# A tile of the small attention in two of every three turns of a fused transformer kernel, instead of one in each of the first sixteen

## The chip, the cores and the metric

One core of a Trainium2 chip runs the whole program; the other cores do nothing for it. The metric is the device time of one execution in microseconds (us). PE is the matrix engine (TensorE; PEld is its weight load, which overlaps the matmuls), DVE is VectorE, ACT is ScalarE, POOL is GpSimd, and SP issues the DMAs. Each engine takes its own instructions in order, and they meet by semaphores.

## The reference

The input is `x` of 4 sequences x 512 tokens x 128 features. It is normalised once (`xn`), and two independent branches are added to `x`:

```python
xn = _layernorm(x, axis=-1)
x = x + attn(xn) + ffn(xn)
```

The first branch, the **small attention**, is one layer: a query projection, a 32-wide latent from which keys and values are made, a rotary turn, and then, for each token by itself, 16 heads of 8 features that attend to each other (a 16 x 16 table for a token), a softmax, the weighted values and an output projection. No token needs another token.

The second branch, the **local transformer**, has 6 layers. Each shifts half of the features by one token, makes queries and keys of 16 heads x 64 features, divides them by their norms, turns them by rotary tables, attends in windows of 32 tokens with a look at the window before, and adds the projected result; then comes a gated feed-forward layer on the shifted, layer-normalised tokens. All arithmetic is fp32.

## The kernel before

The 2048 tokens are 16 tiles of 128 (`TILES` = 4 to a sequence). The local transformer is cut into **units**: one unit is one sequence in one layer, so there are 6 x 4 = 24 units (`UNITS`), and unit u is layer u // 4, sequence u % 4. The program of each engine is a list of **turns** written out by hand, v = -1 to 24 (`run_turns`, L246). In turn v the kernel mainly works on the four tiles of unit v, while the feed-forward part of unit v-1 and the projections of the first tiles of unit v+1 run beside them. A step's argument `off` is the tile, counted from the unit's first (4 and 5 are the first two tiles of the next unit).

The order of each engine's work in a turn stands in its `turn(k)`: PE at L561, ACT at L778, DVE at L1121, POOL at L1286, SP at L315. No scheduler decides anything.

The steps of the local transformer that the text speaks of, on PE: `proj` (L393, queries and keys of a tile), `to_features` (L416, transposes), `token_major` (L402), `local_scores` (L440 the mask, L446 the 128 short score matmuls of a tile), `probs_to_keys` (L462), `weigh_tokens` (L478), `attention_out` (L493), `to_tokens` (L519), `normed_to_features` (L529), `widen` (L545) and `narrow` (L557) of the feed-forward part. On DVE: `rotate` (L1007, L1009), `squared_norms` (L1016), `score_maxima` (L1042), `shift_scores` (L1052), `sum_probs` (L1062), `middle` (L1077), `norm_tokens` (L1096), `gated` (L1110), `finish` (L1118). On POOL: `join` (L1261), `scale` (L1271), `divide` (L1281), and `tables` (L1246), which makes a layer's rotary tables in the last turn of the layer before it (v = 3, 7, 11, 15, 19). In these turns SP also loads the next layer's projection weights (`load_qk`, L273), once the last projection of the old layer is done.

The small attention rides along, one tile in a turn. Whether a turn has one is `Turn.at`, the number of the tile or None:

```python
self.at = v - 1 if 1 <= v <= B * TILES else None
```

A tile goes through PE, ACT, DVE and POOL in one turn: ACT copies the tile (L649), PE makes the latent (L355), ACT adds its bias (L654), PE makes query, key and value (L361, L362), DVE adds biases and turns (L909 to L931), POOL multiplies all pairs of heads (L1230), DVE reduces, takes the maxima and shifts (L938 to L953), ACT does the exponential (L659), POOL multiplies by the values (L1239), DVE sums, inverts, reduces and divides (L961 to L983), PE transposes (L369), ACT copies (L664), PE projects (L376) and DVE stores (L991). The PSUM banks 6 and 7 of the local scores are lent to it, so `local_scores` of tiles 0, 2 and 3 of the same turn waits for its steps `a_bias`, `ot_ready` and `acc_done` (L428 to L432).

The last turn with tiles is 23. After it only turn 24 remains, the feed-forward part of the last unit, and then the sum of the branches (L1200), the transposes to tokens (L637) and the stores.

Of the kernel before, what the change touches and what calls it, by code (L numbers as in the profile page):

```python
# [28 lines left out]
P = 128  # L29
# [39 lines left out]
UNITS = L * B  # L69


class Turn:

    def __init__(self, v):
        self.v = v
        self.at = v - 1 if 1 <= v <= B * TILES else None

    def unit(self, off):
        u = self.v + off
# [26 lines left out]
def program(nc, x, avec, abias, wq, wdown, wup, wout, wqks, wvt, wo, w1, w2, fvec, qks, cst, atab, ftab, out):  # L106
    ctx = ExitStack()
    with ctx:
# [229 lines left out]
        def _(pe):  # L338
# [11 lines left out]
            def latent(k):  # L350
                if k.at is None:
                    return
                pe.wait_ge(S["xcur_ready"], k.v)
                scores_read(pe, k.count(0))
                mm(ps[0:AL, 6, 0:P], wdn_s[:, :], xcur[:, :], start=True, stop=True).then_inc(S["lat_full"], 1)  # L355

            def attention_qkv(k):
                if k.at is None:
                    return
                pe.wait_ge(S["lat_ready"], k.v)  # L360
                mm(ps[:, 6, P:2 * P], xcur[:, :], wq_s[:, :], start=True, stop=True)  # L361
                mm(ps[:, 6, 2 * P:4 * P], lat[:, :], wup_s[:, :], start=True, stop=True).then_inc(S["a_full"], 1)  # L362

            def heads_to_features(k):
                if k.at is None:
                    return
                pe.wait_ge(S["a_o"], k.v)
                scores_read(pe, k.count(2))
                tr(ps[:, 6, 0:P], on[:, :], ident).then_inc(S["ot_full"], 1)  # L369

            def attention_project(k):
                if k.at is None:
                    return
                pe.wait_ge(S["ot_ready"], k.v)
# [44 lines left out]
            def local_scores(k, off, half):  # L419


                if k.tile(off) is None:
                    return
                v, t = k.v, off
                if half == 0:
                    wait(pe, S["sc_used"], k.count(off))
                    if t == 0 and k.at is not None:
                        pe.wait_ge(S["a_bias"], v)  # L428
                    if t == 2 and k.at is not None:
                        pe.wait_ge(S["ot_ready"], v)  # L430
# [211 lines left out]
        def _(act):  # L642
# [3 lines left out]

            def take_tile(k):
                if k.at is not None:
                    fn(xcur[:, :], accT[:, bass.ts(k.v - 1, P)], ACT.Copy).then_inc(S["xcur_ready"], 1)  # L649

            def latent(k):
                if k.at is not None:
                    act.wait_ge(S["lat_full"], k.v)
                    fn(lat[:, :], ps[0:AL, 6, 0:P], ACT.Identity, bias=avs[0:AL, A_BDOWN:A_BDOWN + 1]).then_inc(S["lat_ready"], 1)  # L654

            def attention_exp(k):
                if k.at is not None:
                    act.wait_ge(S["a_sub"], k.v)
                    fn(att[:, :, :], att[:, :, :], ACT.Exp, scale=float(AD) ** -0.5).then_inc(S["a_exp"], 1)  # L659

            def heads_to_features(k):
                if k.at is not None:
                    act.wait_ge(S["ot_full"], k.v)
                    fn(oT[:, :], ps[:, 6, 0:P], ACT.Copy).then_inc(S["ot_ready"], 1)  # L664


# [177 lines left out]
        def _(dve):  # L844
# [60 lines left out]
            def attention_bias(k):  # L905
                if k.at is None:
                    return
                dve.wait_ge(S["a_full"], k.v)
                nc.vector.tensor_tensor(qkv[:, :], ps[:, 6, P:4 * P], abb[:, :], ALU.add).then_inc(S["a_bias"], 1)  # L909

            def attention_turn(k):

                if k.at is None:
                    return
                dve.wait_ge(S["a_bias"], k.v)
# [10 lines left out]
            def attention_rotate(k):  # L926

                if k.at is None:
                    return
                dve.wait_ge(S["a_turned"], k.v)  # L930
                nc.vector.tensor_tensor(rqk[:, :], rqk[:, :], rsin[:, :], ALU.add).then_inc(S["a_rot"], 1)  # L931

            def attention_scores(k):

                if k.at is None:
                    return
                dve.wait_ge(S["a_qk"], k.v)
                nc.vector.tensor_reduce(att[:, :, :].rearrange("p h g -> p (h g)"),  # L938
                                        prod[:, :].rearrange("p (n d) -> p n d", d=AD), AXX, ALU.add).then_inc(S["a_scores"], 1)

            def attention_max(k):

                if k.at is None:
                    return
                dve.wait_ge(S["a_scores"], k.v)
                nc.vector.tensor_reduce(am[:, 0, :], att[:, :, :], AXX, ALU.max, negate=True).then_inc(S["a_max"], 1)

            def attention_shift(k):

                if k.at is None:  # L950
                    return
                dve.wait_ge(S["a_max"], k.v)
                nc.vector.tensor_tensor(att[:, :, :], att[:, :, :], am[:, 0, :].unsqueeze(2).to_broadcast([P, AH, AH]),  # L953
                                        ALU.add).then_inc(S["a_sub"], 1)

            def attention_sums(k):

                if k.at is None:
                    return
                dve.wait_ge(S["a_exp"], k.v)  # L960
                nc.vector.tensor_reduce(am[:, 1, :], att[:, :, :], AXX, ALU.add).then_inc(S["a_sums"], 1)  # L961

            def attention_inverse(k):

                if k.at is None:
                    return
                dve.wait_ge(S["a_sums"], k.v)
                nc.vector.reciprocal(am[:, 2, :], am[:, 1, :]).then_inc(S["a_inverse"], 1)

            def attention_weigh(k):  # L970

                if k.at is None:
                    return
                dve.wait_ge(S["a_pv"], k.v)
                nc.vector.tensor_reduce(oraw[:, :], prod[:, :].rearrange("p (n g) -> p n g", g=AH), AXX, ALU.add).then_inc(S["a_weighed"], 1)

            def attention_divide(k):

                if k.at is None:
                    return  # L980
                dve.wait_ge(S["a_weighed"], k.v)
                dve.wait_ge(S["a_inverse"], k.v)
                nc.vector.tensor_tensor(on[:, :].rearrange("p (h d) -> p h d", d=AD), oraw[:, :].rearrange("p (h d) -> p h d", d=AD),  # L983
                                        am[:, 2, :].unsqueeze(2).to_broadcast([P, AH, AD]), ALU.mult).then_inc(S["a_o"], 1)

            def attention_store(k):

                if k.at is None:
                    return
                dve.wait_ge(S["at_full"], k.v)  # L990
                nc.vector.tensor_scalar(accT[:, bass.ts(k.v - 1, P)], ps[:, 7, 0:P], avs[:, A_BOUT:A_BOUT + 1], None,  # L991
                                        ALU.add).then_inc(S["acc_done"], 1)


# [214 lines left out]
        def _(pool):  # L1209
# [13 lines left out]
            def attention_products(k):  # L1223

                if k.at is None:
                    return
                pool.wait_ge(S["a_rot"], k.v)
# [4 lines left out]
            def attention_values(k):  # L1232

                if k.at is None:
                    return
                pool.wait_ge(S["a_exp"], k.v)
# [153 lines left out]
```

## Time and profile before

| | us |
|---|---|
| median of 3 runs (lowest to highest) | 1729.28 (1727.89 to 1729.67) |
| the profiled execution's own time | 1725.37 |
| its span, first to last instruction | 1723.6 |
| busy time of PE / DVE / POOL / ACT in it | 1624.1 / 1503.6 / 1154.1 / 1050.1 |

The profiled execution is one of its own beside the three; 1.77 us of its time lie outside the span. The busy time of an engine is the time in which at least one of its instructions runs. Where the profile shows idle time of an engine, it names the instruction whose end released it ("issue" where nothing that it shows held the engine).

### The profile page before, as it was taken

The numbers are of one execution on the slowest core, as the hardware profiler recorded it, in microseconds if no ns is written. First come the engines' busy times: TensorE is split into PE (matmuls) and PEld (weight loads), VectorE is DVE, ScalarE is ACT, GpSimd is POOL, SyncE is SP. The second block draws the span as 40 slices with busy tenths as digits, with TensorE's granted clock in tenths as the row PEclk, the third lists the DMA queues.
The fourth block names the chain that finished last, engine by engine and source line by source line (L and its number), as shares of the span: only waits on it lengthen the run. The fifth ranks groups of instructions, "written<-read, shape, count | busy, mean of one in ns | idle before, by whom it ended". The sixth has DMA issues, their size and how long they took to land.

```text
span 1723.6 us, 45905 instructions
## 1 busy us (share of the span) xinstructions
PE 1624.1 (94%) x18944; PEld 943.6 (55%) x18944; DVE 1503.6 (87%) x3017; ACT 1050.1 (61%) x1816; POOL 1154.1 (67%) x544
## 2 busy tenths in 40 slices
PE   2789999999999999999999999999999999999985
PEld 1555555565555555655555555556555555555552
DVE  5799999999999999999989999999788787798742
ACT  1556566576575665765756657557567566576551
POOL 1687877867777768678766787687566665665620
PEclk8899999999999999999999999999999999999988
DMA  4210101111101011011020110111110100101101
GB/s 119 50 23 4 25 6 48 25 40 25 25 2 50 18 43 31 2 25 25 29 50 17 23 26 2 53 25 39 25 25 2 50 14 13 38 4 23 25 2 49
DMA packets 74511, 48.31 MB, mean 28 GB/s; under 512 B 5920, under 2 KB 71616, under 8 KB 73536
## 3 DMA queue, kind: packets, MB, share of 16 engines
q1 hardware_dynamic: 74304, 45.38, 10.7%
q8 instruction: 151, 2.47, 0.6%
q14 instruction: 56, 0.46, 0.1%
HBM read 19.93 MB, written 1.05 MB: 12 GB/s over the span
## 4 chain that ended last, share of the span: by engine, by line
PE 74%; DVE 15%; POOL 4%; issue 4%; DMA 1%; ACT 1%; POOLq 0%; DVEq 0%; SPq 0%
PE banks L493 18%; PE banks L393 16%; PE banks L478 9%; PE banks L416 8%; PE banks L545 8%; PE banks L446 5%; PE banks L462 4%; PE banks L557 4%; DVE sm L1052 2%; DVE ss L1016 2%; DVE negm L1042 2%; POOL rot L1261 2%; DVE ms L1009 1%; DVE prob_sum L1062 1%; PE banks L440 1%
## 5 line engine op out<-in xcount | busy, mean ns | idle before, releaser
L1271 POOL TENSOR_TENSOR rot<-rot,ny 128x1024 f32<-128x1024 f32 x192 | 365.4, 1905 | 315.8 <-DVE ny L872 308.9
L1261 POOL TENSOR_TENSOR rot<-rot,ms 128x1024 f32<-128x1024 f32 x192 | 454.3, 2368 | 15.8 <-DVE ms L1009 15.7
L393 PE MATMUL banks<-wqk,xsa 128*128 128x512 f32 x768 | 403.1, 618 | 16.0 <-DMA wqk<-in_wqks 13.8
L493 PE MATMUL banks<-yT,mh 128*128 128x512 f32 x768 | 347.4, 596 | 0.0
L690 ACT ACTIVATE sq<-banks 128x512 f32<-128x512 f32 x384 | 226.5, 598 | 129.0 <-PE banks L393 127.3
L735 ACT ACTIVATE yT<-banks 128x512 f32<-128x512 f32 x384 | 215.3, 594 | 145.4 <-PE banks L478 143.8
L1007 DVE TENSOR_TENSOR rot<-banks,tab 128x512 f32<-128x512 f32 x384 | 259.7, 676 | 27.1 <-ACT sq L690 26.7
L1281 POOL TENSOR_TENSOR pn<-sm,rinv 128x1024 f32<-128x1024 f32 x96 | 182.8, 1904 | 126.0 <-DVE rinv L1069 125.9
L1009 DVE TENSOR_TENSOR ms<-banks,tab 128x512 f32<-128x512 f32 x384 | 261.9, 682 | 0.3 <-POOL rot L1261 0.2
L416 PEld LDWEIGHTS banks<-consts,rot 128*128 128x128 f32 x1536 | 181.0, 142 | 130.1 <-issue 84.0
L1016 DVE TENSOR_REDUCE ss<-sq 128x16 f32<-128x1024 f32 x192 | 231.9, 1211 | 18.0 <-ACT sq L690 18.0
L493 PEld LDWEIGHTS banks<-yT,mh 128*128 128x128 f32 x768 | 143.1, 191 | 176.3 <-issue 176.3
L416 PE MATMUL banks<-consts,rot 128*128 128x128 f32 x1536 | 218.4, 277 | 19.2 <-POOL rot L1271 15.0
L478 PE MATMUL banks<-pT,x_win 64*128 64x256 f32 x1536 | 224.3, 405 | 3.6 <-issue 1.7
L478 PEld LDWEIGHTS banks<-pT,x_win 64*128 64x128 f32 x1536 | 139.9, 187 | 109.0 <-issue 80.1
L393 PEld LDWEIGHTS banks<-wqk,xsa 128*128 128x128 f32 x768 | 126.0, 193 | 109.2 <-issue 85.8
L711 ACT ACTIVATE kT<-banks 128x512 f32<-128x512 f32 x192 | 106.5, 593 | 125.0 <-PE banks L416 124.9
L711 ACT ACTIVATE qT<-banks 128x512 f32<-128x512 f32 x192 | 111.9, 597 | 96.7 <-PE banks L416 96.7
L446 PE MATMUL banks<-kT,qT 64*32 64x64 f32 x12288 | 150.9, 225 | 9.2 <-issue 9.1
L446 PEld LDWEIGHTS banks<-kT,qT 64*32 64x32 f32 x12288 | 129.4, 105 | 45.9 <-issue 45.9
L1042 DVE TENSOR_REDUCE negm<-banks 128x16 f32<-128x1024 f32 x96 | 117.1, 1220 | 31.5 <-PE banks L446 31.5
L545 PE MATMUL banks<-xn,w_s 128*128 128x512 f32 (+1 forms) x288 | 135.9, 609 | 9.3 <-DVE sm L1052 8.3
(110 smaller groups left out, 1950.5 us busy)
## 6 DMA issues: line engine op xcount, KB each, us to landing
x_win<-x_tok SPq DMA_DIRECT2D x144, 128.0 KB, 2.6
wqk<-in_wqks SPq DMA_DIRECT2D x6, 1024.0 KB, 5.5
wv_s<-in_wvt SPq DMA_DIRECT2D x6, 512.0 KB, 4.3
wo_s<-in_wo SPq DMA_DIRECT2D x6, 512.0 KB, 5.5
x_win<-x_tok SPq DMA_DIRECT2D x48, 64.0 KB, 2.1
x_win<-x_tok SPq DMA_DIRECT2D x48, 48.0 KB, 2.1
w_s<-in_w SPq DMA_DIRECT2D x6, 341.0 KB, 3.1
w_s<-in_w SPq DMA_DIRECT2D x6, 192.0 KB, 3.0
```

Of the source, the lines that this page charges most:

```text
L393: mm(ps[:, (g * 4 + n) % 3, :], xsa[:, c:c + P], wqk[:, n * 512:(n + 1) * 512], start=True, stop=True).then_inc(S["qk_full"], 1)
L416: last = tr(bank[:, j * P:(j + 1) * P], r[:, c * P:(c + 1) * P], ident)
L446: last = mm(ps[W * i:W * i + W, 6 + e, p * 2 * W:(p + 1) * 2 * W], qT[64 * e:64 * e + 64, t % 2, p, W * i:W * i + W], kT[64 * e:64 * e + 6 ...
L478: last = mm(bank[:, i * 256:(i + 1) * 256], x_win[rows, t, w, :], pT[rows, :, W * w:W * w + W], start=True, stop=True)
L493: last = mm(ps[:, 7, :], mh[:, e, p, :], yT[:, e, p, :], start=(n == 0), stop=(n == 2 * PAIRS - 1))
L545: mm(bank[0:m, :], w1_s[:, c0:c0 + m], xnT, start=True, stop=True).then_inc(full, 1)
L690: fn(sq[:, heads, half], ps[:, (g * 4 + n) % 3, :].rearrange("p (h e) -> p h e", e=E // 2), ACT.Square).then_inc(S["sq_ready"], 1)
L1007: nc.vector.tensor_tensor(rot[:, t % 2, heads, here:here + E // 2], src, table(0, here), ALU.mult)
L1009: nc.vector.tensor_tensor(ms[:, heads, there:there + E // 2], src, table(1, there), ALU.mult).then_inc(S["prod_ready"], 1)
L1016: nc.vector.tensor_reduce(ss[:, s * H:(s + 1) * H], sq[:, s * H:(s + 1) * H, :], AXX, ALU.add).then_inc(S["ss_ready"], 1)
L1261: g.tensor_tensor(rot[:, off % 2, heads, :], rot[:, off % 2, heads, :], ms[:, heads, :], ALU.add).then_inc(S["join_done"], 1)
L1271: g.tensor_tensor(rot[:, off % 2, heads, :], rot[:, off % 2, heads, :], ny[:, off % 2, heads].unsqueeze(2).to_broadcast([P, H, E]), ALU.mu ...
```

## The change

The sixteen tiles are no longer in turns 1 to 16, but in the turns 1 to 23 that 3 does not divide: 1, 2, 4, 5, 7, 8, 10, 11, 13, 14, 16, 17, 19, 20, 22, 23. The waits of the small attention, which counted turns, count tiles now. The place of its steps within a turn is the same, and so are all instructions.

```diff
+ATTENTION_TURNS = [v for v in range(1, UNITS) if v % 3]
+assert len(ATTENTION_TURNS) == B * TILES
+
+
 class Turn:
 
     def __init__(self, v):
         self.v = v
-        self.at = v - 1 if 1 <= v <= B * TILES else None
+        self.at = ATTENTION_TURNS.index(v) if v in ATTENTION_TURNS else None
...
             def latent(k):
                 if k.at is None:
                     return
-                pe.wait_ge(S["xcur_ready"], k.v)
+                pe.wait_ge(S["xcur_ready"], k.at + 1)
                 scores_read(pe, k.count(0))
...
                     if t == 3 and k.at is not None:
-                        pe.wait_ge(S["acc_done"], v)
+                        pe.wait_ge(S["acc_done"], k.at + 1)
...
             def take_tile(k):
                 if k.at is not None:
-                    fn(xcur[:, :], accT[:, bass.ts(k.v - 1, P)], ACT.Copy).then_inc(S["xcur_ready"], 1)
+                    fn(xcur[:, :], accT[:, bass.ts(k.at, P)], ACT.Copy).then_inc(S["xcur_ready"], 1)
```

Every other wait of the small attention is changed in the same way (`k.v` to `k.at + 1`). Lines of the changed kernel are 4 further down from L355 on.

The order of PE at the head of turn 3, before. L355 makes the latent, L361 and L362 query, key and value; the short score matmuls L446 are those of the unit's first tile.

```order
L478 MATMUL banks<-pT,x_win 128x256 x4
L355 MATMUL banks<-xcur,wdn_s 32x128
L393 MATMUL banks<-wqk,xsa 128x512
L416 MATMUL banks<-consts,rot 128x128 x8
L361 MATMUL banks<-wq_s,xcur 128x128
L362 MATMUL banks<-wup_s,lat 128x256
L462 MATMUL banks<-consts,pn 128x128 x4
L402 MATMUL banks<-consts,xsa 128x128 x4
L462 MATMUL banks<-consts,pn 128x128 x4
L440 MATMUL banks<-maskb,rowb 128x512 x2
L446 MATMUL banks<-kT,qT 32x64 x64
```

The same place in the changed kernel:

```order
L482 MATMUL banks<-pT,x_win 128x256 x4
L397 MATMUL banks<-wqk,xsa 128x512
L420 MATMUL banks<-consts,rot 128x128 x8
L466 MATMUL banks<-consts,pn 128x128 x4
L406 MATMUL banks<-consts,xsa 128x128 x4
L466 MATMUL banks<-consts,pn 128x128 x4
L444 MATMUL banks<-maskb,rowb 128x512 x2
L450 MATMUL banks<-kT,qT 32x64 x64
```

The three matmuls of the small attention are gone from here, and nothing stands in their place; the same holds for its steps on the other engines, and for the turns 6, 9, 12 and 15.

The order of PE at the head of turn 23 in the changed kernel, the last turn with tiles:

```order
L482 MATMUL banks<-pT,x_win 128x256 x4
L359 MATMUL banks<-xcur,wdn_s 32x128
L397 MATMUL banks<-wqk,xsa 128x512
L420 MATMUL banks<-consts,rot 128x128 x8
L365 MATMUL banks<-wq_s,xcur 128x128
L366 MATMUL banks<-wup_s,lat 128x256
L466 MATMUL banks<-consts,pn 128x128 x4
```

Here, and in the turns 17, 19, 20 and 22, the three matmuls are new; the two of L373 and L380 (before: L369, L376) follow later in the turn.

## Rows read from the trace of the kernel before

**Rows 1.** Page, parts 1, 3 (queue: packets, MB, share) and 4 (chain by engine).

```profile
PE 1624.1 (94%) x18944; PEld 943.6 (55%) x18944; DVE 1503.6 (87%) x3017; ACT 1050.1 (61%) x1816; POOL 1154.1 (67%) x544
...
q8 instruction: 151, 2.47, 0.6%
...
PE 74%; DVE 15%; POOL 4%; issue 4%; DMA 1%; ACT 1%; POOLq 0%; DVEq 0%; SPq 0%
```

**Rows 2.** Busy time by turn: stretches from one first score maximum (L1042) to the next.

```profile
core 0: us, PE busy (x) PEld busy (x) DVE busy (x) ACT busy (x) POOL busy (x), PEclk, DMA share, GB/s
...
113.90:180.90 67.00, 66.32 (x785) 38.57 (x787) 64.22 (x128) 43.55 (x76) 50.39 (x23) 1.00 0.08 17
...
316.60:385.20 68.60, 68.60 (x817) 40.29 (x817) 63.68 (x127) 45.45 (x80) 50.22 (x23) 1.00 0.16 40
...
661.10:729.00 67.90, 66.79 (x785) 38.63 (x785) 64.70 (x128) 43.59 (x76) 48.52 (x23) 1.00 0.08 17
...
1210.80:1275.80 65.00, 64.58 (x775) 37.49 (x775) 55.37 (x114) 42.40 (x72) 41.36 (x21) 1.00 0.08 17
...
1411.00:1478.00 67.00, 67.00 (x808) 39.27 (x808) 55.44 (x114) 44.33 (x76) 41.28 (x21) 1.00 0.11 25
1478.00:1542.60 64.60, 64.53 (x776) 37.42 (x778) 55.29 (x114) 42.27 (x72) 41.31 (x21) 1.00 0.08 17
```

**Rows 3.** Groups by line, PE in the small attention: busy us, mean ns | idle before.

```profile
L362 PE MATMUL banks<-wup_s,lat 32*128 32x256 f32 x32 | 11.1, 426 | 0.0
...
L355 PE MATMUL banks<-xcur,wdn_s 128*32 128x128 f32 x32 | 6.5, 285 | 0.0
L361 PE MATMUL banks<-wq_s,xcur 128*128 128x128 f32 x32 | 6.2, 275 | 0.0
L376 PE MATMUL banks<-oT,wout_s 128*128 128x128 f32 x32 | 6.1, 274 | 0.0
...
L369 PE MATMUL banks<-consts,on 128*128 128x128 f32 x16 | 4.4, 272 | 0.0
```

**Rows 4.** Waits of PE: total us, times, longest us.

```profile
PE banks L416 <- POOL rot L1271: 15.0, 8, 4.8
...
PE banks L446 <- issue: 9.1, 12, 1.6
PE banks L545 <- DVE sm L1052: 8.3, 13, 1.4
PE banks L529 <- DVE xn L1096: 6.3, 3, 4.8
PE banks L416 <- issue: 4.2, 2, 2.3
```

**Rows 5.** The same windows view: from the last turn's first score maximum to the end.

```profile
1609.00:1657.00 48.00, 46.74 (x438) 26.25 (x436) 35.83 (x81) 28.12 (x46) 24.44 (x13) 1.00 0.10 23
1657.00:1723.60 66.60, 43.24 (x261) 23.66 (x260) 16.82 (x36) 14.74 (x23) 3.78 (x2) 0.81 0.12 32
```

**Rows 6.** Timeline of PE, turn 23: start us, us, engine, line, work [idle before <-releaser].

```profile
1667.06 1.85 PE L462 MATMUL banks<-consts,pn 128*128 128x128 f32 x8 [1.98 <-POOL pn L1281]
```

**Rows 7.** Timeline of PE in turn 7.

```profile
559.07 0.65 PE L529 MATMUL banks<-consts,xn 128*128 128x128 f32 x4 [0.72 <-DVE xn L1096]
...
562.19 1.10 PE L545 MATMUL banks<-xn,w_s 128*128 128x512 f32 x2 [1.39 <-DVE sm L1052]
```

**Rows 8.** Timeline of PE in turn 3.

```profile
279.02 0.60 PE L416 MATMUL banks<-consts,rot 128*128 128x128 f32 x4 [1.88 <-issue]
279.45 1.88 PE L393 MATMUL banks<-wqk,xsa 128*128 128x512 f32 x4
```

**Rows 9.** Timeline of PE in turn 19.

```profile
1373.06 1.20 PE L416 MATMUL banks<-consts,rot 128*128 128x128 f32 x7 [2.27 <-issue]
1374.05 3.40 PE L393 MATMUL banks<-wqk,xsa 128*128 128x512 f32 x4
```

**Rows 10.** Windows view of the 3.4 us from the end of that stall on.

```profile
1373.68:1377.09 3.41, 3.41 (x8) 1.38 (x6) 3.41 (x8) 1.75 (x3) 1.90 (x1) 0.50 0.02 5
```

More of the change, by code:

```diff
@@ L359, in attention_qkv @@
                     return
-                pe.wait_ge(S["lat_ready"], k.v)
+                pe.wait_ge(S["lat_ready"], k.at + 1)
                 mm(ps[:, 6, P:2 * P], xcur[:, :], wq_s[:, :], start=True, stop=True)
@@ L366, in heads_to_features @@
                     return
-                pe.wait_ge(S["a_o"], k.v)
+                pe.wait_ge(S["a_o"], k.at + 1)
                 scores_read(pe, k.count(2))
@@ L373, in attention_project @@
                     return
-                pe.wait_ge(S["ot_ready"], k.v)
+                pe.wait_ge(S["ot_ready"], k.at + 1)
                 pe.wait_ge(S["gate0_read"], k.v)
@@ L427, in local_scores @@
                     if t == 0 and k.at is not None:
-                        pe.wait_ge(S["a_bias"], v)
+                        pe.wait_ge(S["a_bias"], k.at + 1)
                     if t == 2 and k.at is not None:
-                        pe.wait_ge(S["ot_ready"], v)
+                        pe.wait_ge(S["ot_ready"], k.at + 1)
                     if t == 3 and k.at is not None:
-                        pe.wait_ge(S["acc_done"], v)
+                        pe.wait_ge(S["acc_done"], k.at + 1)
                     if t == 1 and k.unit(-1):
@@ L648, in take_tile @@
                 if k.at is not None:
-                    fn(xcur[:, :], accT[:, bass.ts(k.v - 1, P)], ACT.Copy).then_inc(S["xcur_ready"], 1)
+                    fn(xcur[:, :], accT[:, bass.ts(k.at, P)], ACT.Copy).then_inc(S["xcur_ready"], 1)
             def latent(k):
                 if k.at is not None:
-                    act.wait_ge(S["lat_full"], k.v)
+                    act.wait_ge(S["lat_full"], k.at + 1)
                     fn(lat[:, :], ps[0:AL, 6, 0:P], ACT.Identity, bias=avs[0:AL, A_BDOWN:A_BDOWN + 1]).then_inc(S["lat_ready"], 1)
@@ L657, in attention_exp @@
                 if k.at is not None:
-                    act.wait_ge(S["a_sub"], k.v)
+                    act.wait_ge(S["a_sub"], k.at + 1)
                     fn(att[:, :, :], att[:, :, :], ACT.Exp, scale=float(AD) ** -0.5).then_inc(S["a_exp"], 1)
@@ L662, in heads_to_features @@
                 if k.at is not None:
-                    act.wait_ge(S["ot_full"], k.v)
+                    act.wait_ge(S["ot_full"], k.at + 1)
                     fn(oT[:, :], ps[:, 6, 0:P], ACT.Copy).then_inc(S["ot_ready"], 1)
@@ L907, in attention_bias @@
                     return
-                dve.wait_ge(S["a_full"], k.v)
+                dve.wait_ge(S["a_full"], k.at + 1)
                 nc.vector.tensor_tensor(qkv[:, :], ps[:, 6, P:4 * P], abb[:, :], ALU.add).then_inc(S["a_bias"], 1)
@@ L914, in attention_turn @@
                     return
-                dve.wait_ge(S["a_bias"], k.v)
+                dve.wait_ge(S["a_bias"], k.at + 1)
                 def heads(a):
@@ L929, in attention_rotate @@
                     return
-                dve.wait_ge(S["a_turned"], k.v)
+                dve.wait_ge(S["a_turned"], k.at + 1)
                 nc.vector.tensor_tensor(rqk[:, :], rqk[:, :], rsin[:, :], ALU.add).then_inc(S["a_rot"], 1)
@@ L936, in attention_scores @@
                     return
-                dve.wait_ge(S["a_qk"], k.v)
+                dve.wait_ge(S["a_qk"], k.at + 1)
                 nc.vector.tensor_reduce(att[:, :, :].rearrange("p h g -> p (h g)"),
@@ L944, in attention_max @@
                     return
-                dve.wait_ge(S["a_scores"], k.v)
+                dve.wait_ge(S["a_scores"], k.at + 1)
                 nc.vector.tensor_reduce(am[:, 0, :], att[:, :, :], AXX, ALU.max, negate=True).then_inc(S["a_max"], 1)
@@ L951, in attention_shift @@
                     return
-                dve.wait_ge(S["a_max"], k.v)
+                dve.wait_ge(S["a_max"], k.at + 1)
                 nc.vector.tensor_tensor(att[:, :, :], att[:, :, :], am[:, 0, :].unsqueeze(2).to_broadcast([P, AH, AH]),
@@ L959, in attention_sums @@
                     return
-                dve.wait_ge(S["a_exp"], k.v)
+                dve.wait_ge(S["a_exp"], k.at + 1)
                 nc.vector.tensor_reduce(am[:, 1, :], att[:, :, :], AXX, ALU.add).then_inc(S["a_sums"], 1)
@@ L966, in attention_inverse @@
                     return
-                dve.wait_ge(S["a_sums"], k.v)
+                dve.wait_ge(S["a_sums"], k.at + 1)
                 nc.vector.reciprocal(am[:, 2, :], am[:, 1, :]).then_inc(S["a_inverse"], 1)
@@ L973, in attention_weigh @@
                     return
-                dve.wait_ge(S["a_pv"], k.v)
+                dve.wait_ge(S["a_pv"], k.at + 1)
                 nc.vector.tensor_reduce(oraw[:, :], prod[:, :].rearrange("p (n g) -> p n g", g=AH), AXX, ALU.add).then_inc(S["a_weighed"], 1)
@@ L980, in attention_divide @@
                     return
-                dve.wait_ge(S["a_weighed"], k.v)
-                dve.wait_ge(S["a_inverse"], k.v)
+                dve.wait_ge(S["a_weighed"], k.at + 1)
+                dve.wait_ge(S["a_inverse"], k.at + 1)
                 nc.vector.tensor_tensor(on[:, :].rearrange("p (h d) -> p h d", d=AD), oraw[:, :].rearrange("p (h d) -> p h d", d=AD),
@@ L989, in attention_store @@
                     return
-                dve.wait_ge(S["at_full"], k.v)
-                nc.vector.tensor_scalar(accT[:, bass.ts(k.v - 1, P)], ps[:, 7, 0:P], avs[:, A_BOUT:A_BOUT + 1], None,
+                dve.wait_ge(S["at_full"], k.at + 1)
+                nc.vector.tensor_scalar(accT[:, bass.ts(k.at, P)], ps[:, 7, 0:P], avs[:, A_BOUT:A_BOUT + 1], None,
                                         ALU.add).then_inc(S["acc_done"], 1)
@@ L1226, in attention_products @@
                     return
-                pool.wait_ge(S["a_rot"], k.v)
+                pool.wait_ge(S["a_rot"], k.at + 1)
                 q = rqk[:, 0:P].rearrange("p (h d) -> p h d", d=AD).unsqueeze(2).to_broadcast([P, AH, AH, AD])
@@ L1235, in attention_values @@
                     return
-                pool.wait_ge(S["a_exp"], k.v)
+                pool.wait_ge(S["a_exp"], k.at + 1)
                 probs = att[:, :, :].unsqueeze(2).to_broadcast([P, AH, AD, AH])
```

## Prediction

> **What bounds the kernel now.** I first read the busy shares of the page: PE is busy for 94% of the span, DVE for 87%, and the chain that ended last lies on PE for 74% [rows 1]. A share over the whole run mixes turns with and without a tile, so the next view is the busy time by turn [rows 2]. A stretch there runs from the first score maximum of a turn to that of the next: it has the middle and the end of its own turn and the head of the next, so it holds one whole tile of the small attention if both turns have one. The stretch of turn 1 has a tile: 67.0 us, PE busy 66.32, DVE 64.22, POOL 50.39. The stretch of turn 21 has none: 64.6 us, PE 64.53, DVE 55.29, POOL 41.31. So PE is the bound in both kinds: it idles for 0.1 us without a tile and for 0.7 us with one. DVE has 2.8 us of air in the one and 9.3 us in the other, and POOL far more. What a tile adds to DVE (64.22 - 55.29 = 8.9 us) and to POOL (9.1 us) is nearly all covered by PE; what it adds to PE is not.
>
> **The price of a tile.** On PE it is five matmuls. Their groups hold 11.1, 6.5, 6.2, 6.1 and 4.4 us for sixteen tiles [rows 3]: 34.3 / 16 = 2.14 us each. Three pairs of stretches at the same place in a layer say the same from outside [rows 2]: turn 1 against 21 is 67.0 - 64.6 = 2.4 us, turn 4 against 20 (first turn of a layer) 68.6 - 67.0 = 1.6 us, turn 9 against 17 67.9 - 65.0 = 2.9 us. Their mean is 2.3 us. I take 2.2 us for a tile in the middle of the run, with bounds of 1.6 and 2.9 us.
>
> **The change, part by part.**
>
> 1. Five tiles leave: the turns 3, 6, 9, 12 and 15 lose one. -5 x 2.2 = -11.0 us.
>
> 2. Four of them go to the turns 17, 19, 20 and 22, which have none. These turns are as full on PE as the others, with idle times of 0.4, 0.0 and 0.1 us in the stretches of 17, 20 and 21 [rows 2], so nothing there takes the five matmuls for free: +4 x 2.2 = +8.8 us. The places also match: counted within a layer, 9 and 17 are second turns, 6 and 22 third, 12 and 20 first, 3 and 19 last. An error in the price falls out of these four pairs.
>
> 3. The fifth goes to turn 23, the last with tiles, in which PE runs out of the next unit's projections. Its stretch up to the last unit but one's end, 1609.0 to 1657.0 us, has PE busy for 46.74 of 48.0 us, still full, and DVE for 35.83 only [rows 5]. So PE pays its 2.14 us here too, while DVE has 12.2 us of air for its 8.9. Later PE waits on chains, 1.98 us for POOL in one place [rows 6], and a tile's step that comes late there is not covered. Lower bound 2.1 us (PE's part alone), upper bound 8.9 us (all of DVE's part behind each other on the path). I take 3.0 us, near the lower end, because the row of the first stretch is the nearest and DVE's air in it exceeds the tile.
>
> 4. In the last turn of a layer POOL also makes the rotary tables, and there PE waits for DVE: 0.72 us at L529 and 1.39 us at L545 in turn 7 [rows 7], 2.1 us together. Before, four tiles lie in such turns (3, 7, 11, 15); now three do (7, 11, 19), and the fourth is in turn 23, which makes no tables. That takes away at most 2.1 us; in turn 3 another stall came first and hid the wait [rows 8], so it can be nothing. I take -1.0 us.
>
> 5. PE has stalls that no engine explains ("issue"): 9.1 us before or within the short score matmuls L446, 4.2 us at L416 in two pieces [rows 4]. The instruction queue moved 151 packets, 2.47 MB, 16 KB each, for some 37,900 instructions of PE [rows 1], about 250 to a packet; I read the stalls as late packets. A tile adds 18 instructions to PE and PEld (785 + 787 in the stretch of turn 1, 776 + 778 in that of turn 21 [rows 2]), so between turns 3 and 23 the edges of the packets fall up to 5 x 18 = 90 instructions elsewhere, and other places are hit. The dearest two are 1.88 us in turn 3 [rows 8] and 2.27 us in turn 19 [rows 9]. After the latter the granted clock was 0.50, the 1.2 GHz level, for the next 3.4 us [rows 10], and four passes of L393 took 3.40 us there against 1.88 us in turn 3 [rows 8, 9]: 1.5 us more. Lower bound -5.7 us (1.88 + 2.27 + 1.5, all gone), upper bound +5.7 us (as much again). Nothing in the order makes them fewer, so I take 0. The Trainium skill (Runtime: NRT & Kernel Launch, Instruction fetch mechanics) says that code comes in 16 KiB blocks of 256 instructions and that crossing an edge is mostly hidden. The size agrees with 16 KB a packet; that it is hidden does not for the 2.27 us. By that rule this term would be nothing with no bounds, and the sum the same.
>
> The changed semaphore counts cost nothing: the waits are as many as before, and a tile now has one or two turns to the next where it had one.
>
> **Sum.** -11.0 + 8.8 + 3.0 - 1.0 + 0 = -0.2 us, on the profiled execution's 1725.37 us (its span of 1723.6 and 1.77 us outside). That execution is 3.9 us (0.23%) below the median of the three runs, 1729.28 us, from which the same -0.2 us gives **1729.1 us**. A measurement of this kernel can tell some 0.2%, 3.5 us, from no change.
>
> **Rivals.**
>
> *Spreading relieves DVE: faster.* In turns with a tile DVE has only 2.8 us of air, and PE waits for DVE at L545 for 8.3 us in 13 pieces, at L529 for 6.3 us, of which 4.8 us in one piece at the end of the run, and for POOL at L416 for 15.0 us in 8 pieces, mostly of the start [rows 4]. If a turn without a tile after every second one lets DVE and POOL catch up, and halves the 8.3 us and what L529 has besides its long piece (1.5 us), it saves some 5 us: 1724 us. Against it: DVE's queue cannot lag by more than the few PSUM banks that PE fills ahead of it, and the stretch of turn 1, which follows a turn without a tile, is already as long as an undisturbed later one. The Trainium skill (Perfetto Trace Analysis, Identifying the Most-Contended Engine) takes matmul busy time for a bad measure of PE and would judge by LDWEIGHTS, 55% here against DVE's 87% [rows 1]; its section Optimization Strategy says that regimes with different bounds may gain by being interleaved, which is what this change does. By these rules the gain is this rival's, as PE would have the air and DVE not. The pairs of stretches speak against it: a tile adds 8.9 us to DVE and only 1.6 to 2.9 us to the length.
>
> *The last turn pays in full: slower.* In turn 23 the tile's steps stand in DVE's queue ahead of the residual sum, the layer norm and the gating, on which the end of the run waits, and PE has no next projections to fill in with. If DVE's air in 1609.0 to 1657.0 us lies behind these steps and not beside them, the term of 3.0 us becomes 8.9 us: 1729.1 + 5.9 = 1735 us. It decides from the point where the tile's 8.9 us exceed the air that is left ahead of the gating. For it: the chain there has little slack (1.98 us of waiting for POOL). Against it: in the first half of turn 23 PE is as full as ever.
>
> *Packets fall worse or better.* With the bounds of step 5, 1723 to 1735 us; either sign, and as likely to be small.
>
> That the change does not do what it says is no rival: the order shows the tiles where they should be.
>
> **How the numbers follow.** The forecast, an exchange of like for like within 3.5 us, has 0.70. Faster by over 0.2% has 0.17: the relief 0.12, lucky packets 0.05. Slower by over 0.2% has 0.13: the last turn 0.08, unlucky packets 0.05. The forecast's own cases lie between 1726 and 1732.5 us; the range takes in the relief's 1724 and most of the way to the last turn's 1735: 1724.0 to 1734.0 us, with 0.2 left outside.
>
> **What would show it.** Right: of a tile, the matmuls L355, L361 and L362 (23.8 / 16 = 1.5 us) stand in the stretch before its turn's first maximum, the rest (0.7 us) behind it. So apart from layer starts and stalls, stretches with a whole tile (1, 10, 13, 22) have about 67 us, those with a tile's end alone (2, 5, 14, 17) about 65.5 us, and those with a head alone (6, 9, 18, 21) about 66 us, wherever in the run they stand. PE's busy share stays above 97% from turn 1 to 22. From turn 23's first maximum to the end it takes about 1 to 3 us more than the 48.0 + 66.6 = 114.6 us of before [rows 5]. Wrong: stretches with a whole tile of under 66 us (relief), 120 us and more after turn 23's first maximum (last turn), or "issue" stalls of PE that differ by 5 us in sum (packets).

## The result, and the profile after

The change makes the kernel slightly faster: 1722.59 us median (1719.96 to 1730.01, 22 runs) against 1726.78 us (1724.22 to 1731.18, 22 runs) for the kernel before in the same sessions. The ratio is 0.9979 with a 95% interval of 0.9969 to 0.9988, some 3.6 us. Measured twice more beside the experiments it was 0.9994 (0.9981 to 1.0007) and 0.9977 (0.9966 to 0.9989). The forecast was no change, 1729.1 us in 1724.0 to 1734.0 us. The median of before, from which the forecast was made, came out 2.5 us lower over 22 runs than over the first three; the rest of the miss, 4.0 us, is the change itself.

The profiled execution took 1721.15 us, its span is 1719.4 us. The page's lines that answer to [rows 1]:

```profile
PE 1624.8 (95%) x18944; PEld 944.0 (55%) x18944; DVE 1499.6 (87%) x3017; ACT 1049.4 (61%) x1816; POOL 1154.0 (67%) x544
...
q8 instruction: 151, 2.47, 0.6%
...
PE 77%; DVE 13%; POOL 4%; issue 4%; DMA 1%; ACT 1%; POOLq 0%; DVEq 0%; SPq 0%
```

PE's busy time is the same within 0.7 us; the span is 4.2 us shorter, so the gain came out of PE's idle time. The busy time by turn, the same view as [rows 2], for the turns 1, 6, 9, 17, 19, 21 and 22:

```profile
core 0: us, PE busy (x) PEld busy (x) DVE busy (x) ACT busy (x) POOL busy (x), PEclk, DMA share, GB/s
...
113.70:180.60 66.90, 66.23 (x785) 38.42 (x785) 64.23 (x127) 43.53 (x76) 50.28 (x23) 1.00 0.08 17
...
451.70:518.30 66.60, 66.06 (x782) 38.34 (x784) 57.24 (x119) 42.83 (x74) 40.90 (x20) 1.00 0.08 17
...
655.10:722.50 67.40, 66.38 (x782) 38.41 (x784) 57.30 (x119) 42.83 (x74) 40.99 (x21) 1.00 0.08 17
...
1197.30:1263.50 66.20, 65.12 (x779) 37.81 (x781) 61.80 (x123) 42.92 (x74) 50.74 (x23) 1.00 0.08 17
...
1329.30:1399.70 70.40, 66.80 (x785) 38.53 (x787) 66.09 (x128) 43.64 (x76) 54.72 (x27) 1.00 0.12 31
...
1468.50:1534.40 65.90, 65.83 (x782) 38.22 (x784) 57.12 (x120) 42.83 (x74) 41.05 (x21) 1.00 0.08 17
1534.40:1603.10 68.70, 66.50 (x785) 38.61 (x786) 64.21 (x127) 43.52 (x76) 52.09 (x23) 1.00 0.08 17
```

Turn 1, with a whole tile, takes what it took before (66.9 us), and turns 6 and 21, with a tile's head alone, take 66.6 and 65.9 us where 66 us were forecast; PE idles there for 0.7 us at most. Turns 9, 17 and 22 are 0.7 to 1.7 us above their forecast (66, 65.5 and 67 us), and PE idles there for 1.0 to 2.2 us, most of it in "issue" stalls. In turn 19, a last turn of a layer, PE is busy for 95%: the forecast of over 97% holds for the turns 1 to 22 together (98%), not for each. The three sections of the run, in the same view (turns 1 to 16, turns 17 to 22, and from turn 23's first score maximum to the end):

```profile
113.70:1197.30 1083.60, 1065.08 (x12613) 619.12 (x12613) 987.82 (x1967) 698.63 (x1212) 771.16 (x359) 1.00 0.11 27
1197.30:1603.10 405.80, 398.08 (x4714) 231.06 (x4716) 368.90 (x736) 260.70 (x452) 288.51 (x133) 1.00 0.09 21
1603.10:1719.40 116.30, 93.05 (x699) 51.27 (x699) 60.14 (x125) 43.51 (x71) 36.39 (x17) 0.86 0.11 28
```

The same sections of the kernel before, profiled a second time (the experiment e17 below):

```profile
113.10:1212.80 1099.70, 1074.42 (x12652) 624.20 (x12654) 1034.77 (x2027) 704.41 (x1230) 816.00 (x369) 1.00 0.11 27
1212.80:1611.10 398.30, 391.38 (x4678) 227.46 (x4680) 334.35 (x685) 255.98 (x436) 251.34 (x125) 1.00 0.09 21
1611.10:1725.90 114.80, 90.08 (x696) 49.76 (x694) 52.64 (x117) 42.82 (x69) 28.21 (x14) 0.89 0.11 28
```

With its first profile (1096.9, 398.2 and 114.6 us) the means of before are 1098.3, 398.2 and 114.7 us; those of three profiles of the change are 1084.3, 407.0 and 116.2 us. So the turns 1 to 16 gave 14.0 us, the turns 17 to 22 took 8.8 us, and the end 1.5 us. My terms put together for these sections are -10.5 (five tiles' ends and four heads of the 2.2 us, and the -1.0 us of the tables), +8.8 and +1.5 us. The second and third are as forecast; 3.5 us too much came out of the first. The waits of PE after, the view of [rows 4]:

```profile
PE banks L420 <- POOL rot L1275: 13.3, 5, 4.8
PE banks L450 <- issue: 11.8, 15, 1.6
PE banks L549 <- DVE sm L1056: 9.4, 11, 1.4
PE banks L533 <- DVE xn L1100: 6.5, 5, 4.8
```

The waits for DVE did not fall (9.4 us against 8.3, 6.5 against 6.3). The waits for "issue" did: 14.6 us in all lines of the view against 19.3. The stalls of 1.88 us in turn 3 and 2.27 us in turn 19 [rows 8, 9] are gone, and with the second the stretch at half the clock [rows 10]. (The prediction calls these two the dearest; one of 1.93 us at L462 in turn 12 stands between them. At about the same time, 927 us, the changed kernel has one of 1.62 us at another instruction.)

### The profile page after: what moved, and what is told of

Same layout as the page of the kernel before. It is cut to its first block, busy times and chain, and to the rows that moved or that the text cites. A ratio compares the mean times of both kernels' runs of the same rounds, so it can differ in the third digit from the quotient of the medians.

```text
span 1719.4 us, 45905 instructions
## 1 busy us (share of the span) xinstructions
PE 1624.8 (95%) x18944; PEld 944.0 (55%) x18944; DVE 1499.6 (87%) x3017; ACT 1049.4 (61%) x1816; POOL 1154.0 (67%) x544
## 4 chain that ended last, share of the span: by engine, by line
PE 77%; DVE 13%; POOL 4%; issue 4%; DMA 1%; ACT 1%; POOLq 0%; DVEq 0%; SPq 0%
PE banks L497 18%; PE banks L397 16%; PE banks L482 9%; PE banks L420 8%; PE banks L549 8%; PE banks L450 6%; PE banks L466 4%; PE banks L561 4%; DVE sm L1056 2%; DVE ss L1020 2%; DVE negm L1046 2%; POOL rot L1265 1%; POOL rot L1275 1%; PE banks L444 1%; DVE ms L1013 1%
## 5 line engine op out<-in xcount | busy, mean ns | idle before, releaser
L450 PE MATMUL banks<-kT,qT 64*32 64x64 f32 x12288 | 152.1, 225 | 12.1 <-issue 11.8
L549 PE MATMUL banks<-xn,w_s 128*128 128x512 f32 (+1 forms) x288 | 136.2, 610 | 10.5 <-DVE sm L1056 9.4
```

Source lines behind the costliest of these rows:

```text
L549: mm(bank[0:m, :], w1_s[:, c0:c0 + m], xnT, start=True, stop=True).then_inc(full, 1)
```

## The experiments

Theory P: the small gain is where the edges of PE's instruction packets happen to fall in the work. Theory R: tiles apart relieve DVE and POOL. Compared below are the lengths of the same sections in each run's profile, and the ratio to the kernel before on the same chip.

**Shifting the packets, tiles untouched (e1 to e3, e13; e5 to e7, e14).** Tiny matmuls, whose result is never read, stand ahead of PE's first projection, where PE waits for weights:

```diff
             pe.wait_ge(S["a_loaded"], 7 * 16)
+            for _ in range(16):
+                mm(ps[0:32, 7, 0:64], ident[0:64, 0:32], ident[0:64, 0:64], start=True, stop=True)
```

Each is 4 instructions (two passes, each with its weights), so 8, 16, 32 and 48 of them are 32, 64, 128 and 192.

e1: 

> The order of the kernel before, with 16 tiny matmuls (64 instructions of PE and PEld) ahead of its first projection, where PE waits 13 us for weights; their result is never read. All packet edges fall 64 instructions earlier in the work. Theory P (the change gained because the edges of PE's instruction packets fall elsewhere): counted from the stalls of the trace before, the edges leave the two places of turns 3, 15 and 19 behind L462 that cost most, and about ten still fall at the end of the first local scores of a turn; 3 to 7 us less than the kernel before, ratio 0.996 to 0.998. Theory R (spreading the tiles relieves DVE and POOL): the tiles stand where they stood, so no change, within 1 us, ratio 0.9995 to 1.0005.

e2: 

> The same with 32 tiny matmuls, 128 instructions. P: six edges instead of nine at the end of the first local scores and one instead of three behind L462 in a turn that loads weights; 4 to 8 us less than the kernel before, ratio 0.995 to 0.998. R: no change, within 1 us.

e3: 

> The same with 48 tiny matmuls, 192 instructions. P: six edges at the end of the first local scores, one behind L462; 4 to 8 us less than the kernel before, ratio 0.995 to 0.998. R: no change, within 1 us.

e4, the change again: 

> The changed kernel as it is, beside the three shifted ones on one chip. Both theories: ratio 0.997 to 0.999 as measured. P says that the shifted kernels before come out at this time or below it, R that they stay 3 to 4 us above it.

e5: 

> The changed kernel with 64 instructions of tiny matmuls ahead of PE's first projection. The four kernels of the old order (none, 64, 128, 192) took 1668.7, 1669.6, 1669.2 and 1671.5 us from turn 0's first score maximum to the end of the span, 1669.7 us in the mean; the changed one 1664.7. Theory P (the gain is the luck of one place of the packet edges): the shifted versions of the changed kernel come out 1 to 5 us slower than it, so that the mean of four lies within 1.5 us of 1669.7. Theory R (tiles apart cost less than tiles turn after turn): each stays at 1663 to 1667 us from turn 0's first score maximum on.

e6: 

> The same with 128 instructions. P: 1666 to 1671 us from turn 0's first score maximum on. R: 1663 to 1667 us, and the turns 1 to 16 take 1082 to 1087 us in each version, where the four of the old order took 1096.9 to 1101.1.

e7: 

> The same with 192 instructions. P: 1666 to 1671 us, R: 1663 to 1667 us, in the same stretch.

e13: 

> The kernel before with 32 instructions of tiny matmuls ahead. From turn 0's first score maximum to the end of the span the four shifts so far took 1668.7, 1669.6, 1669.2, 1671.5 us (mean 1669.7), those of the changed kernel 1664.7, 1665.5, 1672.9, 1676.4 us (mean 1669.9). Theory P (spreading is worth nothing by itself, the edges of the packets decide): between 1664 and 1677 us, and the mean over all shifts of one order stays within 2 us of that of the other. Theory R2 (spreading has a value of its own of some 4 us that two unlucky shifts hid): the old order's further shifts stay at 1668 to 1672 us, and the changed one's go back to 1664 to 1667 us.

e14: 

> The changed kernel with 32 instructions of tiny matmuls ahead. P: between 1664 and 1677 us from turn 0's first score maximum on, and high or low with its issue stalls (16 us of them at 1665, 25 us at 1673). R2: 1664 to 1667 us.

Sections in us (turns 1 to 16, 17 to 22, end), from the first score maxima and the span of each profile; the row of 0 is the mean of two profiles of before and three of the change. What comes ahead of turn 1's first maximum took 113.1 to 115.7 us in all of them:

| instructions ahead | old order | ratio (95%) | changed order | ratio (95%) |
|---|---|---|---|---|
| 0 | 1098.3, 398.2, 114.7 | 1.0003 (0.9989 to 1.0016) | 1084.3, 407.0, 116.2 | 0.9979, 0.9994, 0.9977 |
| 32 | 1096.4, 396.9, 116.3 | 0.9997 (0.9982 to 1.0013) | 1088.6, 400.9, 113.5 | 0.9998 (0.9984 to 1.0012) |
| 64 | 1101.1, 396.1, 113.6 | 1.0016 (1.0004 to 1.0027) | 1085.5, 405.2, 115.8 | 0.9948 (0.9928 to 0.9968) |
| 128 | 1099.8, 394.7, 114.8 | 0.9991 (0.9979 to 1.0003) | 1091.7, 408.2, 114.1 | 1.0025 (1.0011 to 1.0039) |
| 192 | 1099.7, 397.7, 115.0 | 1.0024 (1.0013 to 1.0034) | 1094.1, 408.7, 114.7 | 1.0040 (1.0022 to 1.0057) |
| mean | 1099.1, 396.7, 114.9 | 1.0006 | 1088.8, 406.0, 114.9 | 0.9999 |

What P said of single shifts missed: none of e1 to e3 gained 3 to 8 us, and two lost; from turn 0's first score maximum on, e6, e7 and e14 took 1672.9, 1676.4 and 1662.0 us, outside P's ranges. My count of edges at bad places does not give the size of the stalls. But R missed too (e6 and e7 against its 1663 to 1667 us; only e5, with 1665.5 us, lies inside): a shift alone moves the old order from 0.9991 to 1.0024, and the changed one from 0.9948 to 1.0040, more than the change itself. And the means agree: over five shifts the change gives -10.3 + 9.3 + 0.0 = -1.0 us by the sections and -0.0007 by the ratios, about 1.2 us. The five shifts of the changed order lie up to 14.5 us apart by their sections (standard deviation 5.9 us, for the old order 1.3 us), so the difference of the means has a standard error of 2 to 3 us, and -1 us is not told from nothing.

That the stalls sit on packet edges is shown by counting. I numbered the rows of PE and PEld, with their semaphore waits, from the start of the trace, and took the remainder by 256 for each "issue" stall of over 0.25 us after 60 us. In the two profiles of the kernel before, 15 of 17 and 16 of 18 stalls are at remainder 194 to 196, in the three of the change 15 of 16, 13 of 15 and 15 of 17; with 64, 128 or 192 more instructions ahead nearly all are at 194 to 196 again, thus at other places of the work. The stalls left over stand in turns 23 and 24.

What holds PE at these edges can be read too: the traces keep when each 16 KB packet of the instruction queue (q8) starts and when it lands. I took the packets in order, one to an edge, in the 13 profiles of the table. They have 194 such stalls at edges; 193 of them end 1.19 to 1.67 us after the edge's packet has landed (one 2.33 us), and that packet had started only 2.2 to 3.3 us before the stall's end. From the fifth edge on, none is passed sooner than 1.19 us after the landing. At the edges without a stall the packet had landed 7.7 us earlier in the median. So the stalls are late packets. What decides when a packet is asked for is not shown.

One edge, in the turn 9 of both kernels. Before (e17), it is inside the 128 score matmuls:

```profile
657.39 0.39 PE L440 MATMUL banks<-maskb,rowb 64*128 64x512 bf16 x2
657.72 1.19 PE L446 MATMUL banks<-kT,qT 64*32 64x64 f32 x98
659.98 0.45 PE L446 MATMUL banks<-kT,qT 64*32 64x64 f32 x30 [1.08 <-issue]
```

After, with fewer tiles ahead of it, the same packet ends just behind them, and the stall is smaller:

```profile
653.21 0.39 PE L444 MATMUL banks<-maskb,rowb 64*128 64x512 bf16 x2
653.53 1.48 PE L450 MATMUL banks<-kT,qT 64*32 64x64 f32 x128
654.95 0.48 PE L482 MATMUL banks<-pT,x_win 64*128 64x256 f32 x1
656.11 1.14 PE L482 MATMUL banks<-pT,x_win 64*128 64x256 f32 x7 [0.68 <-issue]
```

These two stalls end 1.25 and 1.26 us after their packets' landing. The dearest stall of all is in the changed order with 192 instructions ahead (e7), again behind a block of short matmuls, and ends 1.42 us after its packet's landing; the windows after it show the clock that was granted (the seventh number):

```profile
374.55 1.48 PE L452 MATMUL banks<-kT,qT 64*32 64x64 f32 x128
379.21 1.06 PE L468 MATMUL banks<-consts,pn 128*128 128x128 f32 x8 [3.18 <-issue]
380.11 1.70 PE L399 MATMUL banks<-wqk,xsa 128*128 128x512 f32 x2
```

```profile
379.20:382.60 3.40, 3.39 (x15) 2.34 (x16) 0.13 (x1) 1.68 (x3) 2.43 (x2) 0.67 0.03 7
382.60:386.00 3.40, 3.40 (x16) 2.05 (x15) 1.97 (x3) 2.69 (x5) 0.00 (x0) 0.83 0.00 0
```

e5's 0.9948 is the best ratio of all, below both kernels, but its profile (span 1720.4 us) is not below that of the change: I take it for an alignment of the same work, not for an improvement that would outlive the next edit.

**Another spacing (e8).** The tiles in the turns that make no tables and leave turn 23 free:

```diff
-ATTENTION_TURNS = [v for v in range(1, UNITS) if v % 3]
+ATTENTION_TURNS = [v for v in range(1, UNITS) if v % 4 != 3][:B * TILES]
```

> The changed kernel with the tiles in the turns that do not make rotary tables: 1, 2, 4, 5, 6, 8, 9, 10, 12, 13, 14, 16, 17, 18, 20 and 21. It keeps turn 23 free, and no tile meets the waits of 2.1 us behind the tables (turns 7, 11 and 19 of the changed kernel). Adding up rows: -1.7 us at the end of the run, -3 x 1.4 to 2.1 us at the waits, +0 to 3 us because tiles come three in a row: 3 to 7 us less than the changed kernel, a span of 1713 to 1717 us. If only the packet edges matter, 1717 to 1723 us; if the distance between tiles is what counts, and not the tables, 1720 to 1723 us.

Span 1723.8 us, ratio 0.9999 (0.9985 to 1.0014): above all three ranges. The end is as before (114.6 us), but PE's wait for DVE at L549 did not go:

```profile
PE banks L549 <- DVE sm L1056: 9.6, 15, 1.4
```

Taking the tiles out of the turns with tables does not take this wait away. The trace of the change says the same: turn 15, which makes tables and has no tile there, waits as long at L549 as turn 7 of before did with one [rows 7].

```profile
1097.65 0.66 PE L533 MATMUL banks<-consts,xn 128*128 128x128 f32 x4 [0.27 <-DVE xn L1100]
1098.23 1.14 PE L482 MATMUL banks<-pT,x_win 64*128 64x256 f32 x8
1100.77 3.67 PE L549 MATMUL banks<-xn,w_s 128*128 128x512 f32 x8 [1.39 <-DVE sm L1056]
```

So does turn 19 of the old order, without a tile, in e1 to e3 (1.39 us each). With the tile goes at most the wait at the layer norm's transposes (0.72 us in turn 7 of before, 0.27 us here). PE's waits for DVE in the five turns with tables sum to 5.6 us before and 7.7 us after, and to 7.2 us in either order in the mean of the five alignments. So the -1.0 us of step 4 did not come; and whatever the spacing saved is inside what an alignment moves.

**Cutting the blocks of short matmuls (e9 to e12).** In both orders, and with 128 instructions ahead:

```diff
                 local_scores(k, 0, 0)
-                local_scores(k, 0, 1)
                 weigh_tokens(k, -1, 0, 2)
+                local_scores(k, 0, 1)
...
                 local_scores(k, 1, 0)
-                local_scores(k, 1, 1)
                 to_features(k, 2, 0, 1)
+                local_scores(k, 1, 1)
...
-                weigh_tokens(k, 1, 2, 4)
                 local_scores(k, 3, 0)
+                weigh_tokens(k, 1, 2, 4)
                 local_scores(k, 3, 1)
```

e9: 

> The order of the kernel before, but the 128 score matmuls of tiles 0, 1 and 3 are cut in halves with other work of the same turn between them (two weighings, one transpose, two weighings), as those of tile 2 already are; all work is the same. Theory P (stalls are late packets, worst where a block of short matmuls eats a whole packet in 1.4 us): the work between the halves gives the next packet about 1 us more, so the issue stalls after turn 0's first score maximum fall from 16 to 22 us to under 10 us, and the time by 5 to 12 us, ratio 0.993 to 0.997. Theory R (DVE and POOL set the pace): the second half of the scores comes 0.4 to 1.1 us later, so DVE's maxima do; no change or up to 5 us slower.

e10: 

> The same cut in the changed kernel. P: issue stalls under 10 us, and with few stalls the two orders of tiles differ by what the tiles cost alone: within 1.5 us of the cut kernel before (my forecast's -0.2 us and -1.0 for the tables). R: 3 to 5 us below the cut kernel before.

e11: 

> The cut kernel before with 128 instructions of tiny matmuls ahead. P: within 2 us of the cut kernel before without them, where the uncut ones moved by up to 3.6 us among four shifts. R: no statement beyond within 2 us.

e12: 

> The cut changed kernel with 128 instructions of tiny matmuls ahead. P: within 2.5 us of the cut changed kernel without them, where the uncut pair differs by 8 us (spans 1719.4 and 1727.7).

All four are about 65 us slower: 1.0378 (1.0356 to 1.0400), 1.0386 (1.0366 to 1.0406), 1.0390 (1.0369 to 1.0412) and 1.0390 (1.0371 to 1.0409). Neither theory said so. The waits of PE in e9:

```profile
PE banks L416 <- POOL rot L1271: 41.9, 21, 4.8
PE banks L440 <- DVE xT L1118: 21.4, 19, 1.2
...
PE banks L440 <- issue: 4.8, 4, 1.2
```

The cut had costs that I had not priced. Tile 3's first half now stands ahead of work that used to cover its wait for `finish`: 21.4 us. And scores that end later make DVE and then POOL later, for which PE waits at L416: 41.9 us against 15.0 [rows 4]; that the later scores are the reason is argued from the order of the work, not shown. And the pieces themselves take longer: PE's busy time is 1654.2 us against 1624.1 us, of which the score matmuls L446 have 167.3 against 150.9 us, about 0.23 us for each of the 72 further cuts. The last line is the largest of "issue", but its four pieces of 1.2 us do not stand at the packet edges. Behind turn 0's first maximum the "issue" stalls sum to 12.1 us with them, where the uncut kernel had 21.4 us by the same count (gaps of any length), so the cut does lower the stalls at the edges as P said, but the price hides it. What the runs do show: in a kernel where PE waits much more for POOL and DVE, the two orders of tiles agree within 0.0012. With four or five runs of each, the changed order is some 1 us the slower, with a standard error of 1.4 us, and R's 3 to 5 us are not there.

**A cut whose block ends no later in the order (e15, e16).**

```diff
-                probs_to_keys(k, -1, 1, 2)
                 local_scores(k, 0, 0)
+                probs_to_keys(k, -1, 1, 2)
                 local_scores(k, 0, 1)
```

e15: 

> The kernel before with the four transposes of the second half of the probabilities put between the two halves of the first tile's scores instead of ahead of them, so the block of short matmuls is cut without its end coming later. P: the stalls at the end of that block (seven of 0.95 to 1.6 us) fall by about half a microsecond each, and with what follows on them 2 to 6 us are saved, ratio 0.997 to 0.999. If the earlier first half waits (for ACT's copies of the transposes, or for the biased values), up to 0.5 us a turn are lost instead, ratio up to 1.006.

e16: 

> The same cut in the changed kernel. P: like the one before, and within 2.5 us of it. R2: 3 to 5 us below it.

The ratios are 1.0005 (0.9995 to 1.0014) and 0.9998 (0.9985 to 1.0011): no gain in either order, and no loss of 0.5 us a turn. By the profiles the issue stalls after turn 0's first maximum are 18.2 and 14.6 us, 3 us or 2 us below those of the uncut kernels' first profiles, about as much as profiles of one kernel differ (16.9 to 20.0 us for the change). But the cut was not free either: PE's busy time is 8.6 us longer in e15 (1632.7 against 1624.1 us), 5.4 us of it in L446, about 0.23 us a cut again. Inconclusive for the size of the stalls; the two orders again agree within 0.0007.

**Both kernels once more (e17, e18).**

> The kernel before itself, against itself. Both theories: ratio within 0.9985 to 1.0015. Theory P says besides that its issue stalls in a second profile are those of the first within some 3 us in sum, at the same instructions (the edges stand still), and that the two dearest, 1.88 us in turn 3 and 2.27 us in turn 19, vary with what else the DMA engines move.

> The changed kernel once more, beside it. By its first measurement ratio 0.9979, by its second 0.9994: between 0.997 and 1.000 here. P: its span lies 2 to 5 us below that of the kernel before in the same call, and its issue stalls 2 to 6 us below.

The kernel before against itself is at 1.0003 (0.9989 to 1.0016), the change at 0.9977 (0.9966 to 0.9989). The edges of before stand still, but the stalls there have other sizes: 1.15 us for the 1.88 in turn 3, 1.92 for the 2.27 in turn 19, and one of 2.18 us in turn 12 that had 1.93. Some are there in one profile alone: 1.47 us at 100 us in the first, 1.45 us at 548 us in the second. The spans, 1725.9 and 1725.4 us, and the issue stalls, 21 and 20 us, do not differ as P said: single executions of one kernel lie some 10 us apart, and this profile of the change is the longest of its three, with a stall of 2.67 us and a stretch at half the clock in turn 20.

Over all five profiles of the two kernels as they stand, the length from turn 1's first maximum to the end is 1611.2 us before and 1607.5 us after in the mean, and the issue stalls in it, by the view, are 18.3 and 14.5 us: the stalls differ by as much as the whole. Over the five alignments these stalls are 17.1 and 17.4 us, no longer fewer in the changed order, and what is left without them, 1593.6 and 1592.3 us, differs by 1.3 us with a standard error of 1.7 us.

## Why the prediction was wrong

The measured 1722.59 us lie 6.5 us below the forecast. 2.5 us of it are the base, the median of three runs that stood high, and 4.0 us the change. Either alone would have left the time inside the range (1726.6 or 1725.1 us).

- **What bounds the kernel: right.** PE is busy for 98% of the turns 1 to 22 after as before, a tile's 8.9 us on DVE and 9.1 us on POOL cost nothing that the stretches show, and within the error of the means tiles cost the same wherever they stand. The Trainium skill (Perfetto Trace Analysis, Identifying the Most-Contended Engine) judges TensorE's headroom by MFU and LDWEIGHTS; the 55% of PEld against DVE's 87% would have made DVE the bound here. PE's waits for DVE at L549 rose by 1.1 us (8.3 to 9.4), and no experiment shows a gain from relieving DVE.
- **Steps 1 and 2, the exchange of tiles: right within the error.** Over five alignments the turns 1 to 16 gave 10.3 us (forecast 10.5 with the tables, 9.5 without) and the turns 17 to 22 took 9.3 us (8.8).
- **Step 3, the last turn:** 3.0 us of which 1.5 us lie behind turn 23's first maximum. There it was 1.5 us as they stand and 0.0 us in the mean of the alignments; the rival that the last turn pays 8.9 us is out.
- **Step 4, the tables: wrong, but small.** The wait of 1.39 us at L549 also stands in turns with tables that have no tile (turn 15 of the change; turns 11 and 15 in e8), so moving a tile out of one could not take 2.1 us away. Over the five alignments the waits for DVE in these turns are 7.2 us in either order.
- **Step 5, the instruction packets, is the step that failed.** "Nothing in the order makes them fewer, so I take 0": for the two kernels as they stand the stalls are 4.7 us fewer in the first pair of profiles (14.6 against 19.3 us) and 3.8 us fewer in the mean of all five, and the half clock in turn 19, 1.5 us, went with them in the first pair. The cause was read rightly: they are late packets, as the landings show. The bounds of -5.7 to +5.7 us were of the right size too. But the order and the counts of instructions fix every edge, and only the size of a stall varies from run to run. So the term had a mean of its own for this change, and 0 was an unknown put at nothing; "lucky packets" deserved far more than 0.05. Its size I could not have had from the edges: my counts of them promised 3 to 8 us less for three shifts, of which two came out slower and one (0.9991) not told from the same. That the shift of this change fell on the good side is luck.

What stays open is whether the spacing is worth anything by itself: the five alignments say -1 us, with a standard error of 2 to 3 us. In the kernels as they stand the stalls differ by 3.8 us and the profiles by 3.7 us, so late packets are enough to account for the gain.

The Trainium skill (Runtime: NRT & Kernel Launch, Instruction fetch mechanics) says that code comes in blocks of 256 instructions and that an edge is mostly hidden. The 256 agrees with the remainders counted above. That it is hidden holds for 132 of 147 edges in the first profile of before; at the others, many of them in or behind a block of 128 short matmuls that takes a whole packet in 1.48 us, it does not, with stalls of up to 3.18 us in e7.

## What to carry to other kernels

When an edit moves equal work between stages with the same bound, the sum is near zero, and what is left is measured against the kernel's own scatter. On an engine with tens of thousands of short instructions, a verdict of a few tenths of a per cent should be taken over several alignments: put a few dozen idle instructions ahead, and see whether the verdict stays. Before cutting a block of matmuls to help one engine, price who waits for its end, what used to cover the wait at its start, and the cut itself (0.23 us of PE's busy time each here).

## What was not expected of the hardware

The stalls of PE that the waits call "issue" stand, in the middle of the uncut kernels' runs, at edges that lie 256 instructions apart, 0.3 to 3.2 us each and 16 to 25 us in a run of 1720 us. PE went on 1.2 to 1.7 us after the edge's packet had landed (once 2.33 us), and past no edge from the fifth on did it go sooner. The edges repeat from run to run and the sizes do not: 1.88 and 1.15 us at an edge in turn 3 of before, 0.80 and 2.67 us at one in turn 20 of the change (e4 and e18). After stalls of 2.27 us (turn 19 of before) and 3.18 us (e7) the granted clock fell to the 1.2 GHz level for some microseconds, although PE had been nearly full until then; after one of 2.26 us in turn 15 of e7 it stayed at the 2.4 GHz level.
